# Two opening loads, up_w's first piece and x, in four transfers of 32 partitions each

## The chip, the cores and the metric

The kernel runs on the 8 cores of one Trainium2 chip, each with its own eighth of the tokens and its own copy of the weights. The metric is the device time of the slowest core in microseconds (us). Before the change it is 75.2 us, the median of 3 runs (74.94 to 75.67).

## The reference, cut to what matters

Two layers run one after the other over x of 64 sequences, 64 tokens and 256 features, in float32. The first is a gated feed-forward layer whose hidden values and second weight are quantised; the second is an adapter whose weights are made anew for each sequence from a condition vector.

```
scale = cond @ norm_w.T + 1.0
h = x * (scale[:, None, :] * rsqrt(mean(x * x) + 1e-6))
val, gate = split(h @ up_w.T)              # up_w is 2048 x 256
h = act_quant(val * gelu(gate))            # 127 steps for each token
x = h @ weight_quant(down_w).T + x         # down_w is 256 x 1024, three values
Wd_b = Wd + 0.1 * (cond @ Wdd.T + bdd)     # 128 x 256 for each of 64 sequences
Wu_b = Wu + 0.1 * (cond @ Wdu.T + bdu)     # 256 x 128 for each of 64 sequences
out = x + relu(x @ Wd_b.T + bd) @ Wu_b.T + bu
```

Wdd and Wdu together hold 65536 x 64 values, 16 MB. They are most of what a core reads.

## The kernel before, in words

A core holds 8 sequences, 512 tokens, as 4 tiles of 128 tokens. The instructions of each engine stand in a fixed order written out by hand; semaphores join them.

All loads are issued by SyncE (SP), in one order, lines 210 to 221: cond_norm (132 KB); the first of the four pieces of up_w (up_raw, 512 KB each, one row of 4 KB in each of 128 partitions); x (x_in, 512 KB, likewise 4 KB in each partition); the adapter's output bias (1 KB, one partition); the other three pieces of up_w; two chunks of generator weights (gen_w, 1 MB each, 8 KB a partition); the adapter's shared rows (0.5 MB); down_w (1 MB); and the other chunks, 16 in all, the last in three transfers. The chunks have 7 slots in SBUF: from the eighth on, `load_chunk` (line 199) first waits until TensorE has used up the slot's earlier chunk. The last four DMAs of SP store the output.

Every transfer raises its semaphore by 16 when all of it has landed. Four places wait for the two loads that the change touches: `high_up` on ScalarE (line 280) for a piece of up_w; and for x `mean_squares` on ScalarE (line 285), `residual` on VectorE (line 457) and TensorE ahead of `turn_x` (line 677).

ScalarE rounds a piece of up_w to its high part (line 282), VectorE and GpSimd take the rest (line 171). TensorE first runs 16 and 44 products on a constant tile (`warm`, line 663), with the small product for the scale between them, then turns x (line 570), and VectorE scales it (line 395) and splits it. Each of the eight `up_product` calls is 12 products of 512 columns (lines 562 to 564). Between these TensorE makes one portion of the generated weights from each chunk (`make_portion`, line 600, the products on line 612). VectorE turns each portion, GpSimd or VectorE adds the base (line 191). The adapter's products come last; its last group of columns needs the last chunk.

Of the kernel before, what the change touches and what calls it, by code (L numbers as in the profile page):

```python
# [13 lines left out]
P = 128  # L14
# [8 lines left out]
FC = FF // P  # L23
HALF = FF // 2
PIECES = 4
STEPS = 16
CHUNKS = 2 * BN // STEPS
DOWN_CHUNKS = CHUNKS // 2
# [25 lines left out]
def portions_until(matrix, end):  # L54

    return sum(matrix * BN <= c * STEPS + first < matrix * BN + end for c, first, _ in PORTIONS)

def build(nc, x_rows, cond_norm, up_w, down_w, gen_w, shared_rows, up_bias, out):
    with ExitStack() as ctx:  # L60
# [7 lines left out]
        x_in = sb("x_in", [P, TILES, D])  # L68
# [3 lines left out]
        scale_t = sb("scale_t", [P, K, LOCAL])  # L72
        up_hi = sb("up_hi", [P, PIECES, K, HALF], F32R)
        up_lo = sb("up_lo", [P, PIECES, K, HALF], F32R)
        down_q = sb("down_q", [P, FC, D], BF16)
# [31 lines left out]
        with ExitStack() as start:  # L107
            up_raw = start.enter_context(nc.sbuf_tensor("up_raw", [P, PIECES, K, HALF], F32))
            down_raw = start.enter_context(nc.sbuf_tensor("down_raw", [P, FC, D], F32))
# [21 lines left out]
        cond_norm_in, x_here, down_in, shared_in, up_bias_in = (  # L131
            sem(n) for n in ("cond_norm_in", "x_here", "down_in", "shared_in", "up_bias_in"))
        up_in = [sem(f"up_in{n}") for n in range(PIECES)]
        chunk_here = [sem(f"chunk_here{s}") for s in range(SLOTS)]
# [59 lines left out]
        @block.sync  # L194
        def _(sp):
            def load_up(n):
                sp.dma_start(up_raw[:, n], up_w[n]).then_inc(up_in[n], 16)  # L197

            def load_chunk(c):
                slot = c % SLOTS  # L200
                if c >= SLOTS:
                    sp.wait_ge(portion_made, c - SLOTS + 1)
                if c < CHUNKS - 1:
                    sp.dma_start(chunk[:, slot], gen_w[c]).then_inc(chunk_here[slot], 16)  # L204
                    return
                for (first, steps), here in zip(LAST_PIECES, last_here):
                    piece = slice(first, first + steps)
                    sp.dma_start(chunk[:, slot, piece, :], gen_w[c][:, piece, :]).then_inc(here, 16)

            sp.dma_start(cond_norm_sb[:], cond_norm).then_inc(cond_norm_in, 16)  # L210
            load_up(0)
            sp.dma_start(x_in[:], x_rows).then_inc(x_here, 16)
            sp.dma_start(up_bias_row[:], up_bias).then_inc(up_bias_in, 16)
            for n in range(1, PIECES):
                load_up(n)
            load_chunk(0)
            load_chunk(1)
            sp.dma_start(shared_sb[:], shared_rows).then_inc(shared_in, 16)  # L218
            sp.dma_start(down_raw[:], down_w).then_inc(down_in, 16)
            for c in range(2, CHUNKS):  # L220
                load_chunk(c)
            for g in range(len(GROUPS)):
                sp.wait_ge(out_made, g + 1)
                sp.dma_start(out[:, out_cols(g)], out_sb[:, out_cols(g)]).then_inc(out_stored[g], 16)
            for stored in out_stored:
                sp.wait_ge(stored, 16)
# [50 lines left out]
        @block.scalar  # L277
        def _(act):
            def high_up(n):
                act.wait_ge(up_in[n], 16)  # L280
                for k in range(K):
                    act.copy(up_hi[:, n, k, :], up_raw[:, n, k, :]).then_inc(up_hi_made, 1)  # L282

            def mean_squares(t):
                act.wait_ge(x_here, 16)
                if t:
                    act.wait_ge(squared, t)
                act.activation(square[:], x_in[:, t, :], ACT.Square, scale=D ** -0.5,
                               accum_out=meansq[:, t:t + 1]).then_inc(squared, 1)

            def gelu_half(t, half):
                act.wait_ge(gate_ready, t * 2 + half + 1)
                act.wait_ge(rms_steps, RMS_STEPS * (t // PAIRS + 1))
                if t:
                    act.wait_ge(hid_made, t * 2 + half - 1)
                act.activation(gelu[:, half, :], gate_ps[half][:], ACT.Gelu, scale=rms[:, 4, t:t + 1]  # L296
                               ).then_inc(gelu_done, 1)

            def copy_quant(t):
                act.wait_ge(quant_turned, t + 1)  # L300
                for n in range(2):
                    blocks = slice(n * FC // 2, (n + 1) * FC // 2)
                    act.copy(quant_t[:, t, blocks, :], bank_t[:, blocks, :]).then_inc(quant_copied, 1)  # L303

            def copy_x1(t):
                act.wait_ge(x1_turned, t + 1)
                act.copy(x1_t[:, t].rearrange("p k c -> p (k c)"), x1_t_ps).then_inc(x1_copied, 1)

            def high_h(t):
                act.wait_ge(h_scaled, t + 1)  # L310
                act.copy(h_hi[:, t], h_all[:, t]).then_inc(h_hi_made, 1)

            def round_hid(t):
                values = hid[:, t % 2]
                act.wait_ge(peak_steps, (t + 1) * PEAK_STEPS)
                act.activation(values, values, ACT.Identity, scale=peak[:, t, 3:4], bias=magic  # L316
                               ).then_inc(hid_rounded, 1)

            magic = numbers[:, 3:4]
            w = down_raw[:].rearrange("p c d -> p (c d)")  # L320
            act.wait_ge(numbers_made, 4)
            act.activation(weight_sum[:, 1:2], numbers[:, 0:1], ACT.Gelu).then_inc(table_loaded, 1)
            high_up(0)
            mean_squares(0)
            mean_squares(1)
            high_h(0)
            high_h(1)
            high_up(1)
            mean_squares(2)
            mean_squares(3)  # L330
            high_up(2)
            high_up(3)
            gelu_half(0, 0)
            high_h(2)
            gelu_half(0, 1)
            high_h(3)
            gelu_half(1, 0)
            round_hid(0)
            gelu_half(1, 1)
            act.wait_ge(up_bias_spread, 1)  # L340
            act.copy(up_bias_sb[:], up_bias_ps).then_inc(up_bias_made, 1)
            copy_quant(0)
            gelu_half(2, 0)

            act.wait_ge(down_in, 16)
            act.activation(down_size[:], down_raw[:], ACT.Abs, accum_out=weight_sum[:, 0:1]).then_inc(weights_summed, 1)
            round_hid(1)
            gelu_half(2, 1)

            act.wait_ge(weight_steps, 2)  # L350
            act.activation(w, w, ACT.Identity, scale=weight_sum[:, 2:3], bias=magic).then_inc(weight_steps, 1)
            copy_quant(1)
            gelu_half(3, 0)
            round_hid(2)
            gelu_half(3, 1)
            copy_quant(2)
            round_hid(3)
            copy_x1(0)
            copy_quant(3)
            copy_x1(1)  # L360
            copy_x1(2)
            copy_x1(3)
            act.wait_ge(shared_in, 16)
            for half in range(HALVES):
                cols = slice(half * TOKENS // HALVES, (half + 1) * TOKENS // HALVES)
                act.wait_ge(down_ready, half + 1)
                act.activation(down_relu[:, cols], down_ps[half][:, 0:TOKENS // HALVES], ACT.Relu, bias=down_bias).then_inc(relu_done, 1)

        @block.vector
        def _(dve):  # L370
# [79 lines left out]
            def residual(t):  # L450

                dve.wait_ge(peak_steps, t * PEAK_STEPS + 2)
                dve.tensor_scalar(factor[:, t:t + 1], peak[:, t, 1:2], weight_sum[:, 1:2], 1.0 / QMAX,
                                  ALU.mult, ALU.mult).then_inc(factor_made, 1)
                dve.wait_ge(factor_made, t + 1)
                dve.wait_ge(x_here, 16)
                dve.wait_ge(y_ready, t + 1)
                dve.scalar_tensor_tensor(out=x1[:, t, :], in0=y_ps[t], scalar=factor[:, t:t + 1], in1=x_in[:, t, :],
                                         op0=ALU.mult, op1=ALU.add).then_inc(x1_made, 1)
# [88 lines left out]
        def _(pe):  # L548
# [125 lines left out]
            last.then_inc(scale_ready, 1)  # L674
            warm(WARM[1])
            pe.wait_ge(identf_made, 1)
            pe.wait_ge(x_here, 16)
            for t in range(TILES):
                turn_x(t)
            pe.wait_ge(up_bias_in, 16)  # L680
# [61 lines left out]
def shared_layouts(np, up_w, down_w, wd, bd, wu, bu, wdd, bdd, wdu, bdu):  # L742
# [8 lines left out]
    return {  # L751
        "up_w": halves.reshape(PIECES, P, K, HALF),
        "down_w": down_w.reshape(D, FC, P).transpose(2, 1, 0),
# [44 lines left out]
```

## Time and profile before

| | before |
|---|---|
| runs | 75.67, 74.94, 75.2 us; median 75.2 us |
| profiled execution | 75.13 us |
| its slowest core (core 0) | span 73.4 us |
| spans of the 8 cores | 73.4, 72.0, 72.5, 72.0, 73.0, 72.0, 72.7, 72.1 us |
| TensorE busy on core 0 | 64.8 us (88% of the span) |
| VectorE, ScalarE, GpSimd busy | 44.7, 30.0, 22.8 us |
| DMA on core 0 | 21.72 MB, 296 GB/s over the span, 4329 packets |

The span runs from the first to the last instruction of a core. The profiled execution's time is 1.73 us above the span of its slowest core. The page's DMA share is the mean busy share of the 16 DMA engines of a core; as packets overlap and are booked whole, it can pass 1 in a short stretch. A transfer's landing is seen by when its waiter starts.

### The profile page before, as it was taken

Reading aid. Unit: us, or ns where it says so; the run is one execution under the profiler, and the core shown is the slowest. Engines: PE = TensorE matmul, PEld = TensorE weight load, DVE = VectorE, ACT = ScalarE, POOL = GpSimd, SP = SyncE. Lnnn points to the kernel's source line nnn. Section 1 sums busy time; section 2 is a strip of 40 time slices with the busy share of each in tenths; the row PEclk is TensorE's granted clock in tenths of the full one; section 3 lists DMA queues with packets and bytes.
Section 4 is the critical chain, followed back from the end, with each engine's and each line's share of the span. In section 5 each row is a group of like instructions: output and inputs, shape, how many; then the busy total and the mean of one; then the engine's idle time right before and its main releaser. Section 6 shows DMA issues by size and latency. Waiting matters only on the chain.

```text
span 73.4 us, 1365 instructions; the slowest of 8 cores (72.0 to 73.4 us)
## 1 busy us (share of the span) xinstructions
PE 64.8 (88%) x496; PEld 41.9 (57%) x497; DVE 44.7 (61%) x88; ACT 30.0 (41%) x52; POOL 22.8 (31%) x48
## 2 busy tenths in 40 slices
PE   2899999997999998999999999899999919958940
PEld 2799966672688384574837464644957105613530
DVE  2010379899949694377899695975824553075940
ACT  5204399893085169958770348542222000000000
POOL 5100748971003304012080400266970120400060
PEclk9999999999999999999999999999999999999999
DMA  0989989999899999999999999999999999987331
GB/s 5 141 223 293 284 266 366 351 250 346 302 340 326 353 375 335 340 326 344 326 339 366 353 335 348 339 326 348 344 375 331 304 331 375 322 262 294 118 107 36
DMA packets 4329, 21.72 MB, mean 296 GB/s; under 512 B 481, under 2 KB 994, under 8 KB 2274
## 3 DMA queue, kind: packets, MB, share of 16 engines
q1 hardware_dynamic: 4322, 21.63, 90.0%
q8 instruction: 4, 0.07, 0.4%
q14 instruction: 3, 0.02, 0.1%
HBM read 21.11 MB, written 0.52 MB: 295 GB/s over the span
## 4 chain that ended last, share of the span: by engine, by line
DMA 53%; PE 21%; DVE 9%; SPq 8%; issue 3%; ACT 2%; DVEq 0%
DMA chunk<-in_gen_w 53%; PE bank_g L612 7%; PE bank L562 4%; PE bank L564 3%; PE bank L563 3%; SPq L197 3%; DVE columns L472 2%; DVE quant L431 2%; ACT hid L316 2%; DVE peak L417 2%; PE bank_t L578 2%; SPq L204 2%; PE bank L589 1%; DVE last_columns L468 1%; SPq L218 1%
## 5 line engine op out<-in xcount | busy, mean ns | idle before, releaser
L191 POOL TENSOR_TENSOR w<-columns,base 128x256 f32<-128x256 f32 (+2 forms) x13 | 11.0, 852 | 39.6 <-DVE columns L472 26.7
L612 PE MATMUL bank_g<-chunk,cond_blocks 128*32 128x512 f32 (+1 forms) x128 | 16.2, 583 | 3.4 <-DMA chunk<-in_gen_w 3.4
L472 DVE STREAM_TRANSPOSE columns<-bank_g 128x512 f32<-128x512 f32 x15 | 10.7, 712 | 9.2 <-PE bank_g L612 9.0
L562 PE MATMUL bank<-up_hi,h_lo 128*128 128x512 f32 x32 | 13.3, 415 | 0.2
L564 PE MATMUL bank<-up_hi,h_hi 128*128 128x512 f32 x32 | 12.5, 392 | 0.0
L563 PE MATMUL bank<-up_lo,h_hi 128*128 128x512 f32 x32 | 12.5, 391 | 0.0
L296 ACT ACTIVATE gelu<-bank,rms 128x512 f32<-128x512 f32 x8 | 5.5, 688 | 7.9 <-PE bank L564 7.9
L562 PEld LDWEIGHTS bank<-up_hi,h_lo 128*128 128x128 f32 x32 | 6.0, 188 | 4.2 <-issue 2.5
L409 DVE TENSOR_TENSOR hid<-gelu,bank 128x512 f32<-128x512 f32 x8 | 5.5, 684 | 4.5 <-ACT gelu L296 2.6
L665 PE MATMUL bank<-dense 128*128 128x128 bf16 x60 | 6.7, 311 | 1.5 <-DVE dense L483 1.5
L612 PEld LDWEIGHTS bank_g<-chunk,cond_blocks 128*32 128x32 f32 x128 | 2.7, 108 | 8.1 <-DMA chunk<-in_gen_w 4.7
L665 PEld LDWEIGHTS bank<-dense 128*128 128x128 bf16 x60 | 6.2, 149 | 1.5 <-DVE dense L483 1.5
L564 PEld LDWEIGHTS bank<-up_hi,h_hi 128*128 128x128 f32 x32 | 6.0, 188 | 1.4
L563 PEld LDWEIGHTS bank<-up_lo,h_hi 128*128 128x128 f32 x32 | 6.0, 188 | 1.0
L282 ACT CAST up_hi<-up_raw 128x512 fp32r<-128x512 f32 x8 | 4.6, 617 | 4.5 <-DMA up_raw<-in_up_w 4.5
L171 DVE TENSOR_TENSOR up_lo<-up_raw,up_hi 128x512 fp32r<-128x512 f32 x7 | 4.6, 687 | 2.9 <-ACT up_hi L282 2.8
L303 ACT COPY quant_t<-bank_t 128x512 bf16<-128x512 bf16 x8 | 4.3, 588 | 4.9 <-PE bank_t L578 4.9
L316 ACT ACTIVATE hid<-hid,numbers,peak 128x1024 f32<-128x1024 f32 x4 | 4.9, 1234 | 0.2 <-DVE peak L424 0.2
L417 DVE TENSOR_REDUCE peak<-hid 128x1 f32<-128x1024 f32 x4 | 4.9, 1220 | 0.1
L252 POOL TENSOR_TENSOR rms<-rms,numbers 128x2 f32<-128x2 f32 x6 | 3.6, 594 | 0.5
L271 POOL TENSOR_TENSOR x_biased<-x,up_bias_sb 128x128 f32<-128x128 f32 x8 | 3.6, 482 | 0.0
L578 PEld LDWEIGHTS bank_t<-ident_b,quant 128*128 128x128 bf16 x32 | 1.8, 98 | 3.0 <-issue 2.5
(82 smaller groups left out, 74.8 us busy)
## 6 DMA issues: line engine op xcount, KB each, us to landing
chunk<-in_gen_w SPq DMA_DIRECT2D x15, 1024.0 KB, 20.9
up_raw<-in_up_w SPq DMA_DIRECT2D x4, 512.0 KB, 8.7
down_raw<-in_down_w SPq DMA_DIRECT2D x1, 1024.0 KB, 19.8
shared_sb<-in_shared_rows SPq DMA_DIRECT2D x1, 512.5 KB, 16.7
x_in<-in_x_rows SPq DMA_DIRECT2D x1, 512.0 KB, 7.2
chunk<-in_gen_w SPq DMA_DIRECT2D x1, 512.0 KB, 16.1
chunk<-in_gen_w SPq DMA_DIRECT2D x2, 256.0 KB, 16.3
out<-out_sb SPq DMA_DIRECT2D x1, 256.0 KB, 2.9
```

The costliest lines, as they stand in the source:

```text
L171: engine.tensor_tensor(up_lo[:, n, k, :], up_raw[:, n, k, :], up_hi[:, n, k, :].bitcast(F32), ALU.subtract).then_inc(made, 1)
L191: engine.tensor_tensor(w1[:, matrix, :, :, cols], made.rearrange("p n (k b) -> p b k n", k=K), shared, ALU.add).then_inc(placed, 1)
L296: act.activation(gelu[:, half, :], gate_ps[half][:], ACT.Gelu, scale=rms[:, 4, t:t + 1]).then_inc(gelu_done, 1)
L316: act.activation(values, values, ACT.Identity, scale=peak[:, t, 3:4], bias=magic).then_inc(hid_rounded, 1)
L409: dve.tensor_tensor(hid[:, t % 2, half * HALF:(half + 1) * HALF], gelu[:, half, :], val_ps[half][:], ALU.mult).then_inc(hid_made, 1)
L417: dve.tensor_reduce(top, values, AX.X, ALU.max, apply_absolute_value=True).then_inc(peak_steps, 1)
L472: dve.transpose(columns[:, q % COPIES, cols], portion_ps[q][:, cols]).then_inc(portion_turned, 1)
L562: pe.matmul(bank[:], lo, up_hi[:, piece, k, :], start=(k == 0), stop=False)
L563: pe.matmul(bank[:], hi, up_lo[:, piece, k, :], start=False, stop=False)
L564: last = pe.matmul(bank[:], hi, up_hi[:, piece, k, :], start=False, stop=(k == K - 1))
L612: last = pe.matmul(portion_ps[q][own, 0:steps * TILE], cond_blocks[:], chunk[:, slot, first:first + steps, own], start=True, stop=True, ti ...
L665: pe.matmul(banks[0][:, 0:P], dense[:, 0:P], dense[:, 0:P], start=True, stop=True)
```

## The change

The loads of up_w's first piece and of x are each issued as four transfers, of partitions 0 to 31, 32 to 63, 64 to 95 and 96 to 127. The four raise the same semaphore, so that all four waits now ask for 64 in place of 16. Each row of a partition is as long as before, and the order of the loads stays.

```
+PARTS = 4
+PART = P // PARTS
...
-            load_up(0)
-            sp.dma_start(x_in[:], x_rows).then_inc(x_here, 16)
+            for part in range(PARTS):
+                rows = slice(part * PART, (part + 1) * PART)
+                sp.dma_start(up_raw[rows, 0], up_w[0][rows]).then_inc(up_in[0], 16)
+            for part in range(PARTS):
+                rows = slice(part * PART, (part + 1) * PART)
+                sp.dma_start(x_in[rows], x_rows[rows]).then_inc(x_here, 16)
             sp.dma_start(up_bias_row[:], up_bias).then_inc(up_bias_in, 16)
...
-                act.wait_ge(up_in[n], 16)
+                act.wait_ge(up_in[n], 16 if n else 16 * PARTS)
...
-                act.wait_ge(x_here, 16)
+                act.wait_ge(x_here, 16 * PARTS)
...
-                dve.wait_ge(x_here, 16)
+                dve.wait_ge(x_here, 16 * PARTS)
...
-            pe.wait_ge(x_here, 16)
+            pe.wait_ge(x_here, 16 * PARTS)
```

## Rows read from the trace of the kernel before

**Rows 1.** Chain that ended last, core 0: start us, us, what.
```profile
49.24 17.05 DMA chunk<-in_gen_w
...
66.34 1.11 PE bank_g L612 x8
```

**Rows 2.** Waits on core 0: us in total, times, longest us.
```profile
PE bank_g L612 <- DMA chunk<-in_gen_w: 3.4, 4, 1.6
```

**Rows 3.** Busy time by stretch, core 0; the last two columns are DMA share and GB/s.
```profile
1.50:2.40 0.90, 0.90 (x10) 0.90 (x11) 0.00 (x0) 0.72 (x2) 0.54 (x2) 1.00 0.58 147
2.40:5.20 2.80, 2.55 (x20) 2.29 (x19) 0.51 (x3) 0.00 (x0) 0.00 (x0) 1.00 0.95 165
3.60:4.00 0.40, 0.40 (x2) 0.40 (x3) 0.21 (x2) 0.00 (x0) 0.00 (x0) 1.00 0.00 0
...
5.20:7.40 2.20, 2.20 (x24) 2.20 (x22) 0.15 (x1) 0.87 (x2) 0.00 (x0) 1.00 0.98 287
7.40:12.20 4.80, 4.67 (x34) 3.88 (x33) 3.04 (x8) 3.46 (x11) 3.11 (x6) 1.00 1.01 304
30.00:60.00 30.00, 28.39 (x211) 17.12 (x208) 21.28 (x39) 13.23 (x20) 10.46 (x15) 1.00 1.00 339
```

**Rows 4.** The same for core 1.
```profile
1.50:2.40 0.90, 0.90 (x10) 0.90 (x11) 0.00 (x0) 0.72 (x2) 0.54 (x2) 1.00 0.64 156
2.40:5.20 2.80, 2.80 (x22) 2.53 (x21) 0.51 (x3) 0.00 (x0) 0.00 (x0) 1.00 0.92 232
...
4.00:4.60 0.60, 0.60 (x6) 0.57 (x7) 0.17 (x1) 0.00 (x0) 0.00 (x0) 1.00 0.22 14
5.20:7.40 2.20, 2.20 (x23) 2.20 (x22) 0.69 (x1) 1.14 (x2) 0.60 (x1) 1.00 0.92 302
7.40:12.20 4.80, 4.64 (x35) 3.44 (x33) 3.38 (x8) 4.03 (x13) 3.57 (x9) 1.00 1.04 328
30.00:60.00 30.00, 29.36 (x229) 17.15 (x228) 21.41 (x38) 12.08 (x18) 10.72 (x16) 1.00 1.00 342
```

**Rows 5.** Spans and granted TensorE clock of the cores.
```profile
core 0: 73.4 us, clock 1.000
core 1: 72.0 us, clock 1.000
core 2: 72.5 us, clock 0.998
...
core 7: 72.1 us, clock 0.997
```

**Rows 6.** DMA issues of SP on core 0 in order of time: start us, us.
```profile
0.74 0.38 SPq L210 DMA_DIRECT2D cond_norm_sb<-in_cond_norm  x1
1.18 0.42 SPq L197 DMA_DIRECT2D up_raw<-in_up_w  x1
1.65 0.42 SPq L212 DMA_DIRECT2D x_in<-in_x_rows  x1
2.12 0.33 SPq L213 DMA_DIRECT2D up_bias_row<-in_up_bias  x1
2.50 1.61 SPq L197 DMA_DIRECT2D up_raw<-in_up_w  x3
```

**Rows 7.** The same in the stretch 7 to 12 us.
```profile
6.85 4.34 SPq L204 DMA_DIRECT2D chunk<-in_gen_w  x5
```

**Rows 8.** Waits of SP's DMA queue on core 0.
```profile
SPq L204 <- PE bank_g L612: 35.6, 8, 7.6
```

**Rows 9.** Instructions in order of time, core 0, 0 to 14 us.
```profile
6.53 1.14 ACT L282 CAST up_hi<-up_raw 128x512 fp32r<-128x512 f32 x2 [4.30 <-DMA up_raw<-in_up_w]
...
8.85 0.42 ACT L288 ACTIVATE square<-x_in 128x256 f32<-128x256 f32 x1 [1.19 <-DMA x_in<-in_x_rows]
...
9.14 0.61 PE L570 MATMUL bank_g<-ident,x_in 128*128 128x128 f32 x4
```

**Rows 10.** Packets, from the page.
```profile
DMA packets 4329, 21.72 MB, mean 296 GB/s; under 512 B 481, under 2 KB 994, under 8 KB 2274
```

## The prediction

> **What bounds the kernel now.** The profile is read from the end backwards. The chain of waits ends on a chunk of generator weights that lands 17.05 us after its issue, and TensorE starts on it at once [rows 1]. The transfer alone explains a fraction of that: 1.05 MB at 339 GB/s takes 3.1 us. The other 14 us are spent behind chunks issued earlier, so the DMA engines have a queue several chunks deep. The view of busy time by stretch says the same: from 30 to 60 us they are busy 1.00 of the time, at 339 GB/s on core 0 and 342 on core 1 [rows 3, 4]. TensorE, though busy, waits for chunks four times, 3.4 us in all [rows 2]. So the end is set by when the stream of loads got going, plus bytes over rate: a microsecond in which the DMA engines move nothing early on is a microsecond at the end, while a microsecond of later compute is first taken out of TensorE's waits.
>
> The start is the slow part. From 2.4 to 5.2 us core 0 moves 165 GB/s and core 1 232, together 397 of the 681 that the two move later; core 0 stands still from 3.6 to 4.0 us, core 1 nearly so from 4.0 to 4.6 [rows 3, 4]. By 7.4 us core 0 has moved 0.9 x 147 + 2.8 x 165 + 2.2 x 287 = 1.23 MB, core 1 (156, 232, 302) 1.45 MB. The 0.23 MB between them are 0.67 us at 339 GB/s, and core 0 ends 1.4 us after core 1 [rows 5]: what is lost at the start is not won back. The even cores all end late (72.5 to 73.4 us), the odd ones early (72.0 to 72.1).
>
> cond, up_w's first piece and x are 0.135 + 0.524 + 0.524 = 1.18 MB. By the same sums x's last byte moves at 7.25 us on core 0 and 6.5 on core 1. These are the marks for what follows.
>
> **Part 1: six more issues on SP.** An issue of this kind takes 0.42 us, and the next starts 0.47 us after it [rows 6]. The four parts of up_w run from 1.18 to 3.06 us, those of x to 4.94, the bias to 5.32 (0.38). Then up_w's second piece is issued at 5.32 in place of 2.50, and everything behind it up to the seventh chunk, whose issue ended at 11.19 us [rows 7], 2.8 us later. The eighth chunk's issue waits 7.6 us for its slot anyway [rows 8], so the delay ends there, with 4.8 us to spare. What hides the delay until then is the backlog. cond is issued at 0.74, and with 0.58 of the stretch to 2.4 us busy its bytes start by some 1.9, so about 1.1 us lie between an issue and its first bytes. The second piece can flow from 6.4 us: 0.85 us before core 0 runs out of x, 0.1 us before core 1 does. Within the parts 0.131 MB come every 0.47 us, 279 GB/s, above both cores' rates there. I cost it at nothing. No row has an issue of 32 partitions. The low end is the one-partition bias load, 0.38 us a step; the high end 4.34 / 5 = 0.87 us, the pace of the chunk issues from 6.85 us on [rows 7]. I take 0.47, the rows of the same tensors. From 0.57 us on, core 0 runs dry (1.18 + 8 x 0.57 + 0.38 + 1.1 = 7.2); at 0.87 it idles 2.3 us.
>
> **Part 2: six more completions.** 481 packets are under 512 bytes [rows 10], 30 transfers x 16 and one more, so a transfer ends with 16 small packets; there will be 96 more. Data rows stay as they are. The price of one more transfer comes from two stretches with transfers of different size. Core 1 moves the 0.524 MB pieces at 328 GB/s, 1.60 us each, and the 1.05 MB chunks at 342, 3.07 us each [rows 4]; 2 x 1.60 - 3.07 = 0.13 us a transfer. Core 0 (304 and 339) gives 0.35. Six are 0.8 us on core 1, 2.1 on core 0; the low end is 0, if the engines overlap them. I take core 1's, whose stretch was less disturbed, and only the share in which the engines work at their later rate, 397 / 681 = 0.58, since the rest of the start is idle or stalled: **+0.45 us**.
>
> **Part 3: where the rows land.** Each part writes 32 partitions, two rows for each of 16 DMA engines. No row of the trace shows a load of that shape. Bounds: at 165 GB/s, the slowest stretch, the 1.049 MB of the parts take 6.4 us from 2.4, to 8.8, +1.5 us on core 0; at 279, the pace of the issues, 3.8 us, to 6.2, -1.1 us. I take 0: the start is already below half rate, whatever shape is loaded.
>
> **Part 4: the waits.** All four ask for the full 64, so no engine reads a quarter early. up_w's first piece is used at 6.53 us, x at 8.85, and TensorE turns x at 9.14 [rows 9]. If x lands up to a microsecond later, ScalarE and the TensorE products behind `turn_x` start later, and the 3.4 us of waits for chunks [rows 2] shrink by as much. No cost.
>
> **Sum.** 75.13 us (core 0's span of 73.4 and 1.73 around it) + 0 + 0.45 + 0 + 0 = **75.6 us**. The profiled execution lies 0.07 us below the median of 75.2. A measurement of this kernel can tell about 1%, 0.75 us, from no change: under 74.45 is faster, over 75.95 slower.
>
> **Rivals.**
>
 It decides below 1.049 / (7.25 - 2.4) = 216 GB/s on core 0. For it: nothing is measured with fewer partitions. Against: the start moves 165 to 232 GB/s already, so part of such a limit would be hidden. Chance 0.14. The Trainium skill (SBUF — State Buffer, section "Door 1: The DMA port swizzle") holds that 32 partitions reach 8 of the 16 ports and measured 189 GB/s for them against 328 for 128 partitions; an estimate by that page is x's end at 8.0 us and 75.8 us in all. No run here shows it yet.
>
> *SP becomes the bound* (slower). If a part's issue takes midway between the break-even of 0.57 and 0.87, 0.72 us, core 0 is dry for 8 x 0.15 = 1.2 us between x and the second piece: **76.3 us**; at 0.87, 77.4. For it: the later issues did slow down to that pace. Against: those stood behind megabytes, and the first ones took 0.42. Chance 0.12.
>
> *The slow cores catch up* (faster). The time is core 0's, and core 0 lags because it stood still while core 1 moved. Parts that arrive every 0.47 us hold the leading core to 279 GB/s, where core 1 moved (0.65 - 0.01) / 2.2 = 290 outside its gap; and each engine's reads are spread differently. If the lag of 0.67 us is halved and core 0's stop of 0.4 us goes, that is -0.7 us: **74.4 us**; with the whole difference to the odd cores, -1.4, 73.7. It decides if core 0 has moved over 1.38 MB by 7.4 us (1.23 and 0.15 for the completions). For it: the alternating stops, and that even cores alone are late. Against: 279 is barely less than 290, and the difference may have nothing to do with the shape of the loads. Chance 0.29.
>
> **How the numbers follow.** The forecast has 0.45, its own range 75.0 to 76.2: 0.36 of it within 1%, 0.09 slower. The half rate and the SP bound are slower, 0.26. Of the catching up 0.22 is faster, 0.07 within 1%. So faster 0.22, same 0.43, slower 0.35. The range goes from 74.3 to 76.9; left out are the larger part of the gain (0.09), and above, the longer issues, a half rate with the completions on top and core 0's price in part 2 (0.11).
>
> **What would show it.** Part 1: the second piece's issue at about 5.3 us, and no stretch around 6.4 to 8 us with DMA share well below 1. Part 2: 577 packets under 512 bytes, and the rate from 7.4 us on as before. Part 3: core 0 above 216 GB/s from 2.4 us to the end of x. Part 4: TensorE's waits for chunks shrink if x lands later. The forecast is wrong if the second piece's issue comes after 6 us, if x lands over a microsecond later or earlier on core 0, or if the even and odd cores' spans draw level.

## The result, and the profile after

The changed kernel takes 77.03 us, the median of 6 runs (76.45 to 78.13); the kernel before took 75.9 beside it. The ratio of the comparable runs is 1.0203, 95% interval 1.0154 to 1.0252: 1.5 us slower, above the range that was predicted, with a forecast of no change. The comparisons leave out runs in which one half of the chip was disturbed, which leaves one experiment with a single run and no interval, while seven of the traces read below are of such runs (the changed kernel again and third, the first run each of SP waiting and of x's parts on ScalarE's queue, x late too, the seven idle loads issued later, and the late chunks in neighbouring partitions).

The profiled execution took 76.92 us, with core 5 the slowest. Spans and granted clock of four cores:

```profile
core 0: 74.3 us, clock 0.991
core 1: 73.1 us, clock 0.996
...
core 5: 75.1 us, clock 0.995
...
core 7: 73.8 us, clock 1.000
```

Every core is later than it was [rows 5]: core 0 by 0.9 us, core 1 by 1.1, core 7 by 1.7, and 1.4 in the mean of all 8. The end of the chain, read on core 5, is of the kind seen before [rows 1], a chunk that lands late and the products on it:

```profile
50.16 17.97 DMA chunk<-in_gen_w
68.17 1.11 PE bank_g L618 x8
```

So the question is again what the loads had moved by when. SP's issues on core 0 (start us, us):

```profile
0.74 0.38 SPq L212 DMA_DIRECT2D cond_norm_sb<-in_cond_norm  x1
1.17 1.81 SPq L215 DMA_DIRECT2D up_raw<-in_up_w  x4
3.03 1.81 SPq L218 DMA_DIRECT2D x_in<-in_x_rows  x4
4.88 0.32 SPq L219 DMA_DIRECT2D up_bias_row<-in_up_bias  x1
5.24 1.30 SPq L199 DMA_DIRECT2D up_raw<-in_up_w  x3
```

A part is issued every 0.46 us, the price of a whole load [rows 6], and the second piece of up_w at 5.24 in place of 2.50. Busy time by stretch on core 0, then core 1 (the last two columns are DMA share and GB/s):

```profile
2.40:5.20 2.80, 2.80 (x23) 2.58 (x22) 0.51 (x3) 0.00 (x0) 0.00 (x0) 1.00 1.02 192
5.20:7.40 2.20, 2.20 (x23) 2.20 (x22) 0.47 (x1) 1.14 (x2) 0.00 (x0) 1.00 1.00 212
7.40:12.20 4.80, 4.11 (x31) 3.22 (x30) 2.53 (x8) 2.44 (x8) 2.85 (x6) 1.00 1.00 211
30.00:60.00 30.00, 29.39 (x216) 17.12 (x208) 21.18 (x39) 14.34 (x21) 10.13 (x15) 1.00 0.99 342
```
```profile
2.40:5.20 2.80, 2.80 (x23) 2.58 (x22) 0.51 (x3) 0.00 (x0) 0.00 (x0) 1.00 0.96 151
5.20:7.40 2.20, 2.20 (x23) 2.20 (x22) 0.00 (x0) 0.49 (x1) 0.00 (x0) 1.00 1.11 244
7.40:12.20 4.80, 3.48 (x29) 2.67 (x28) 2.65 (x7) 3.21 (x10) 2.56 (x4) 1.00 0.96 298
30.00:60.00 30.00, 29.11 (x216) 17.27 (x216) 21.30 (x39) 13.19 (x19) 10.45 (x15) 1.00 1.00 343
```

From 30 us on nothing has changed [rows 3, 4]. The loss lies ahead of 12.2 us, and more than half of it behind 7.4 us, when the parts are nearly through (0.29 of 0.50 MB in the mean of the cores, by the table below): from 7.4 to 12.2 us core 0 falls from 304 to 211 GB/s. Yet the DMA share there is 1.00, as before (1.01). By that share the engines are not idle; some rows of 4 KB take them much longer. In the packet records of the 8 cores such a row takes 245 ns in the mean there, 203 before, with the median at 159 in both.

The table sums this up, and the experiments with it. The rates are means over the 8 cores of that view. MB is what a core moved from 2.4 to 12.2 us (the first rate by 5.0 us and the second by 4.8). The last two columns are counted in the trace's records of single packets, rows of 4 KB alone: those over 0.8 us, a core, that start from 7.4 to 12.2 us, and the median of those that start from 5.2 to 7.4, all cores together. The last row is three kernels whose opening is that of the kernel before and whose chunks are cut only later (below); it shows what an opening varies by when nothing in it is changed.

| kernel | second piece issued, core 0 | GB/s 2.4 to 7.4 | GB/s 7.4 to 12.2 | MB | rows over 0.8 us | median row, ns | ratio to before |
|---|---|---|---|---|---|---|---|
| before | 2.50 | 235 | 326 | 2.74 | 3 | 159 | 1 |
| changed | 5.24 | 193 | 266 | 2.24 | 9 | 255 | 1.020 (1.015 to 1.025) |
| changed, again | 5.25 | 185 | 267 | 2.21 | 12 | 225 | 1.014 (1.005 to 1.023) |
| changed, third | 5.24 | 188 | 282 | 2.29 | 7 | 229 | 1.011 (1.000 to 1.022) |
| strided parts | 6.73 | 177 | 245 | 2.06 | 13 | 159 | 1.036 (1.028 to 1.043) |
| two halves | 4.20 | 193 | 317 | 2.49 | 4 | 267 | 1.005 (0.995 to 1.014) |
| whole, seven idle issues | 4.54 | 211 | 307 | 2.53 | 7 | 159 | 1.014 (1.008 to 1.021) |
| whole, SP waits | 5.25 | 205 | 271 | 2.33 | 12 | 159 | 1.012 (0.994 to 1.030) |
| whole, SP waits, again | 4.89 | 204 | 289 | 2.41 | 10 | 159 | 1.008 (1.002 to 1.014) |
| whole, x late too | 4.89 | 214 | 295 | 2.49 | 9 | 159 | no interval |
| x's parts on ACT | 3.41 | 216 | 328 | 2.65 | 2 | 165 | 1.004 (0.993 to 1.014) |
| x's parts on ACT, again | 3.40 | 210 | 324 | 2.60 | 2 | 190 | 0.996 (0.991 to 1.001) |
| opening as before, three traces | 2.50 | 207 to 210 | 316 to 327 | 2.56 to 2.62 | 4 to 6 | 159 | (see the late chunks) |

The changed kernel is 0.50 MB behind at 12.2 us, 1.46 us at 342 GB/s; measured are 1.5, and 1.4 in the mean of the spans. In this pair of executions what was not moved early is paid at the end one to one. As a rule for the table that is not shown. Differences of under 0.2 MB say nothing, since openings that nobody changed lie 0.12 to 0.18 MB below the one trace of before. And the same sum misses other measured times by up to 0.7 us either way: 2.0 us against 2.7 for the strided parts, 0.4 against -0.3 for x's parts on ACT, again.

### The profile page after: what moved, and what is told of

Its sections match the earlier page's. It is cut to its first block, busy times and chain, and to the rows that moved or that the text cites. A ratio compares the mean times of both kernels' runs of the same rounds, so it can differ in the third digit from the quotient of the medians.

```text
span 75.1 us, 1372 instructions; the slowest of 8 cores (73.1 to 75.1 us)
## 1 busy us (share of the span) xinstructions
PE 65.2 (87%) x497; PEld 42.2 (56%) x497; DVE 44.8 (60%) x88; ACT 30.0 (40%) x52; POOL 22.4 (30%) x48
## 4 chain that ended last, share of the span: by engine, by line
DMA 51%; PE 20%; SPq 11%; DVE 9%; issue 4%; ACT 2%; DVEq 0%
DMA chunk<-in_gen_w 51%; PE bank_g L618 7%; PE bank L568 4%; PE bank L570 3%; PE bank L569 3%; SPq L218 2%; SPq L215 2%; SPq L206 2%; DVE columns L478 2%; DVE quant L437 2%; ACT hid L322 2%; DVE peak L423 2%; SPq L199 2%; PE bank_t L584 2%; SPq L224 1%
## 5 line engine op out<-in xcount | busy, mean ns | idle before, releaser
L193 DVE TENSOR_TENSOR w<-columns,base 128x256 f32<-128x256 f32 x5 | 3.2, 636 | 0.5
```

Source lines behind the costliest of these rows:

```text
L193: engine.tensor_tensor(w1[:, matrix, :, :, cols], made.rearrange("p n (k b) -> p b k n", k=K), shared, ALU.add).then_inc(placed, 1)
```

## The experiments

The theory: up_w's second piece, and what is queued behind it on SP, is issued too late to be ready when the parts have landed, and its rows then take long. The rivals: parts of 32 neighbouring partitions move at a lower rate; each transfer has a cost of its own.

**The shape of the parts, and their count.** Four kernels on one chip. First, the parts take every fourth partition, so that each spans the whole of SBUF:

```
-                rows = slice(part * PART, (part + 1) * PART)
+                rows = slice(part, P, PARTS)
```

> The four parts take every fourth partition (0, 4, 8, ... 124, then 1, 5, ...) in place of 32 neighbouring ones; count, bytes, issues and waits are those of the changed kernel, which ran 1.5 us over before. Shape theory (32 neighbouring partitions share half of the ways into SBUF; the rows of x then took 300 ns in the mean, 225 before): the time falls back to within 0.5 us of before, and by 7.4 us each core has moved what it moved before. Count theory (each transfer more costs some 0.25 us, whatever it writes): +1.5 us over before, as changed. Issue theory (SP's issues, 2.8 us later, starve the engines): +1.5 us too.

It is the slowest of the four, 1.036. SP's issues on core 0 tell why:

```profile
1.19 2.42 SPq L215 DMA_DIRECT2D up_raw<-in_up_w  x4
3.65 2.50 SPq L218 DMA_DIRECT2D x_in<-in_x_rows  x4
6.73 1.31 SPq L199 DMA_DIRECT2D up_raw<-in_up_w  x3
```

An issue of this form takes 0.61 us, the second piece comes at 6.73, and 2.06 MB are moved by 12.2 us. The rows of x are back at 159 ns, and it does not help: the shape is not what decides here, the later issue fits.

Then two parts of 64 partitions in place of four:

```
-PARTS = 4
+PARTS = 2
```

> Two transfers of 64 neighbouring partitions each in place of four of 32: two more transfers than before, not six. Shape theory: partitions 0 to 63 share the same half of the ways as 0 to 31, so the loss stays, +1.0 to +1.5 us over before. Count theory: a third of the loss, +0.5 us. Issue theory: the rest is issued 0.9 us later in place of 2.8, so +0.5 us or nothing.

Level, 1.005. x's rows are as long as in the changed kernel (267 ns), but with the second piece issued at 4.20 the rate from 7.4 us on is nearly back:

```profile
4.20 1.57 SPq L199 DMA_DIRECT2D up_raw<-in_up_w  x3
...
7.40:12.20 4.80, 4.31 (x30) 3.36 (x29) 2.84 (x8) 3.16 (x9) 2.67 (x5) 1.00 1.03 326
```

Then four parts cut along the row, each 1 KB in all 128 partitions (x's lines; up_w's first piece likewise):

```
-                sp.dma_start(x_in[rows], x_rows[rows]).then_inc(x_here, 16)
+                sp.dma_start(x_in[:, part], x_rows[:, part]).then_inc(x_here, 16)
```

> Four transfers each again, but cut along the row: each writes 1 KB in all 128 partitions. As many transfers and issues as in the changed kernel; packets of 1 KB, 768 more of them. Shape theory: no loss but what smaller packets cost (1 KB rows of cond took 47 ns each, four 188 against 159 ns for a row of 4 KB: 16 rows an engine, +0.5 us at most if nothing hides it). Count theory: +1.5 us and more. Issue theory: +1.5 us.

1.027 (1.014 to 1.040): rows of a quarter of the length cost as much as the changed kernel's parts, with the second piece at 5.35. It can't tell the lateness from the price of short rows.

Last, the kernel before with seven loads of 1 KB between x and the bias. Only the issue of what follows moves, to 4.54 us:

```
+            for n in range(7):
+                sp.dma_start(spare[:, n], up_bias).then_inc(spare_in, 16)
```

> The kernel before, its loads whole, with seven loads of 1 KB into a spare row issued between x and the bias: the second piece of up_w is then issued 2.7 us later, about as in the changed kernel, with nothing cut. Issue theory: +1.5 us over before, with DMA share well below 1 between 6 and 8 us. Shape theory: no change, within 0.4 us. Count theory: the seven are tiny and each runs on one engine, so +0.1 to +0.4 us.

1.014 (1.008 to 1.021), with both loads whole: the late issue and the seven small loads together cost about a microsecond. In the rate the odd cores pay (core 1 first) and the even ones do not (core 0 second), though the last core to end in that execution is core 6:

```profile
7.40:12.20 4.80, 4.80 (x34) 4.22 (x32) 2.69 (x7) 2.97 (x8) 3.16 (x6) 1.00 0.99 275
```
```profile
7.40:12.20 4.80, 4.67 (x36) 3.88 (x34) 2.50 (x7) 3.19 (x10) 2.35 (x7) 1.00 1.04 334
```

The prediction gave the odd cores the thinner margin, 0.1 us against 0.85. But the split is not shown to come from the late issue: in one of the unchanged openings cores 1 and 3 are behind as well, with 2.36 and 2.30 MB by 12.2 us against 2.70 and 2.64 on cores 0 and 2.

**Controls on other chips.** The same seven loads behind the last piece of up_w, where they delay only the chunks:

> The seven small loads of e4 again (that run: 1.4% over before), now issued after the last piece of up_w and ahead of the first chunk. As many transfers as in e4, but what is late is the first chunk: issued about 6.3 us, and the engines do not come to it before 11 us. Lead theory (after the opening the bytes of a transfer cannot move until some 2.9 us after its issue, and an issue that comes later than 2.9 us before the engines reach it leaves them waiting): no loss, within 0.3 us of before. Count theory (each more transfer costs by itself): +1.0 us as in e4.

1.017 (1.007 to 1.027), where less was expected, though the rate from 7.4 to 12.2 us is 318 GB/s. On this noisier chip the kernel before took from 76.1 to 79.7 us; the trace of the seven later loads shows no loss in the opening (2.59 MB by 12.2 us, where unchanged openings on that chip have 2.56 to 2.62), and what the time comes from stays open. It speaks against reading the seven issues of the run above as lateness alone; that such a small load has a cost of its own is not ruled out.

The changed kernel with pieces 2 to 4 on ScalarE's queue (act in place of sp for `load_up`):

> The changed kernel, its eight parts as they are, with the other three pieces of up_w issued by ScalarE's DMA queue at the start, ahead of its table load, so that no issue of them waits for the parts (the order of the bytes changes: the pieces share the engines with the parts). Lead theory: the engines always have work, so the loss of 1.5 us goes, to within 0.4 us of before, below it if the standstills of the start are filled too. Count and shape theories: +1.5 us stays, or 1.0 at least.

1.083 (1.074 to 1.091). The three pieces are now issued ahead of everything, so they share the engines with the parts, and the first piece that is needed comes last. ScalarE's first rows on core 0:

```profile
0.73 1.38 ACTq L324 DMA_DIRECT2D up_raw<-in_up_w  x3
...
12.32 1.14 ACT L286 CAST up_hi<-up_raw 128x512 fp32r<-128x512 f32 x2 [8.68 <-DMA up_raw<-in_up_w]
```

The experiment changed the order of the bytes, and tells nothing of the issue.

x whole on ScalarE's queue, with no part cut:

> The kernel before, with x, whole, issued by ScalarE's queue at about 0.8 us, ahead of its table load, in place of SP at 1.65. Lead theory: x's bytes can move from 3.7 us in place of 4.6, so the odd cores' standstill between up_w's first piece and x shrinks; -0.3 to -0.9 us. Count and shape theories: no transfer is added or changed in shape, so no change, within 0.3 us.

1.005 (1.000 to 1.010), 2.74 MB by 12.2 us, as many as before and 0.1 MB more than unchanged openings on that chip. A faster opening was to be had in issues (the second piece at 2.00 us) and brought no time. That the backlog before was already early enough would explain it, but was not tested.

**The price of the shape where the queue is deep.** Chunks 2 and 3, which move between 24 and 30 us, are cut in place of the opening loads: into four of 32 neighbouring partitions, into four of every fourth partition, and along the row into four of 2 KB. TensorE waits for all four. The first of the three:

```
+                if c in (2, 3):
+                    for part in range(4):
+                        rows = slice(part * TILE, (part + 1) * TILE)
+                        sp.dma_start(chunk[rows, slot], gen_w[c][rows]).then_inc(chunk_here[slot], 16)
```

> The kernel before, with the third and fourth chunk of generator weights (1 MB each) loaded in four transfers of 32 neighbouring partitions: six more transfers, as in the change, but far behind in the queue, some 15 us after their issue. Lead theory: no loss from the cut itself. Count theory: +1.5 us. Shape theory: if neighbouring partitions slow a transfer down as the rows of x in the changed kernel (265 ns in the middle for 4 KB, 16 engines: 247 GB/s in place of 340), the 2.1 MB take 2.3 us more, and the stretch in which they move, some 22 to 33 us, shows under 270 GB/s.

> The third and fourth chunk in four transfers each, as in e7, whose stretch from 24 to 30 us fell to 198 to 242 GB/s; here each takes every fourth partition. Shape theory: the stretch keeps over 310 GB/s and the time is within 0.5 us of before. Count theory: +2 us and more and under 250 GB/s, as in e7.

> The same two chunks in four transfers each, cut along the row: 2 KB in each of the 128 partitions. Shape theory: no loss, within 0.5 us, over 310 GB/s from 24 to 30 us. Count theory: as e7.

1.037 (1.027 to 1.047), 1.014 (1.000 to 1.027) and 1.065 (1.048 to 1.083). Core 1 from 24 to 30 us, neighbouring partitions first, then every fourth:

```profile
24.00:30.00 6.00, 5.90 (x35) 3.68 (x33) 3.94 (x9) 3.47 (x6) 2.13 (x2) 1.00 1.02 198
```
```profile
24.00:30.00 6.00, 5.71 (x40) 3.27 (x32) 3.77 (x8) 4.26 (x6) 0.86 (x1) 1.00 1.01 337
```

Over the 8 cores it is 198 to 242 GB/s against 324 to 337. Both are four transfers of the same bytes at a DMA share of 1: the count costs no rate, the place of the rows costs a third of it (224 against 329 in the mean). That agrees in size with the Trainium skill (SBUF — State Buffer, section "Door 1: The DMA port swizzle"), which gives 189 GB/s for 32 partitions from 0 and 328 for 128. Another section of that page, "Can I just issue two DMAs to hit both halves?", says that the only way to hit all ports is one transfer that spans all 128 partitions. The strided parts, 32 partitions each, differ from that: they reach 324 to 337 GB/s, where the kernel before has 322 to 359. The cut along the row gave 169 to 237 GB/s, which was not expected and is not explained.

**Late issue and cut apart.** SP waits for the scale's product ahead of the bias; both loads stay whole and early:

```
             sp.dma_start(x_in[:], x_rows).then_inc(x_here, 16)
+            sp.wait_ge(scale_made, 1)
             sp.dma_start(up_bias_row[:], up_bias).then_inc(up_bias_in, 16)
```

> The kernel before with no transfer added and none cut: SP waits ahead of the bias load until VectorE has made the scale (4.8 us), so the second piece of up_w is issued at some 5.2 us, as in the changed kernel (5.24 to 5.31). Lead theory (bytes move only some 2.9 us after an issue): the second piece moves from 8.1 us, the engines are through with x by 6.5 (odd cores) to 7.3 us (even), so +0.7 to +1.6 us over before, with rates under 200 GB/s around 7 to 8 us. Shape and count theories: no change, within 0.3 us.

And the changed kernel with x's four parts on ScalarE's queue, ahead of its table load, so that all eight parts stay and SP issues the second piece at 3.4 us:

```
-                sp.dma_start(x_in[rows], x_rows[rows]).then_inc(x_here, 16)
+                act.dma_start(x_in[rows], x_rows[rows]).then_inc(x_here, 16)
```

> The changed kernel with the four parts of x issued by ScalarE's queue at the start (e8, x whole there, cost 0.5%); SP issues the second piece of up_w at some 3.4 us in place of 5.3. All eight parts and their shape stay. Lead theory alone: what is left is e8's, 0.3 to 0.5 us over before. Shape theory alone: +1.5 us as changed, or more. Both at work: between, +0.7 to +1.2 us.

The intervals, 0.994 to 1.030 and 0.993 to 1.014, were too wide, so both ran again in five rounds on one chip with the changed kernel and a fourth, in which cond is issued after x:

> The changed kernel again, unaltered, beside the three others of this job, so that all are compared with the same runs of before. All theories: 1.5 to 2.5% over before (+1.1 to +1.9 us), and from 7.4 to 12.2 us some 265 GB/s in the mean of the cores, where before had 326.

> e12 again (eight parts, those of x issued by ScalarE's queue, the second piece of up_w by SP at 3.4 us), beside the changed kernel. Lead theory: within 0.7% of before, at least 1% under the changed kernel, and over 310 GB/s from 7.4 to 12.2 us. Shape and count theories: level with the changed kernel.

> e9 again (loads whole, SP waits until 4.8 us, the second piece issued at 5.2 us), whose interval reached from -0.6 to 3.0%. Lead theory: +0.8 to +1.8% over before, 255 to 290 GB/s from 7.4 to 12.2 us. Shape and count theories: no change, within 0.4%.

> The kernel before with cond issued after x, so that up_w's first piece and x are issued 0.44 us earlier. Lead theory: x's bytes may move from some 4.1 us in place of 4.6, and the gap ahead of them on the odd cores starts and ends earlier: -0.2 to -0.5 us, if the even cores gain too. Shape and count theories: no change. A loss is possible in all if the small product for the scale, which needs cond, comes too late for the scaling of x (9.5 us): it does not, by some 3 us.

Changed 1.014, with x's parts on ScalarE's queue 0.996, whole with a late second piece 1.008 (intervals in the table). The changed kernel and its twin with x's parts elsewhere do not overlap. Core 0 of the twin, its issues and its rate (the share and GB/s last):

```profile
0.73 1.83 ACTq L324 DMA_DIRECT2D x_in<-in_x_rows  x4
...
3.40 1.53 SPq L199 DMA_DIRECT2D up_raw<-in_up_w  x3
...
7.40:12.20 4.80, 4.15 (x39) 3.58 (x37) 1.48 (x4) 2.51 (x8) 1.38 (x2) 1.00 1.02 331
```

Eight parts with their shape and their completions cost nothing measurable in this order of issue. The twin changes two things at once, though: the second piece comes 1.85 us earlier, and x's parts 2.3 us earlier and beside those of up_w. The kernels of the next section look at x's share. Late issue alone, with no part, shows on core 0 as

```profile
4.89 1.29 SPq L197 DMA_DIRECT2D up_raw<-in_up_w  x3
...
7.40:12.20 4.80, 3.35 (x24) 3.01 (x22) 1.59 (x4) 2.26 (x8) 1.75 (x3) 1.00 0.97 301
```

and costs 0.6 us (0.1 to 1.1), about half of the changed kernel's 1.1 on this chip; these two intervals overlap. cond after x is 1.008 (1.003 to 1.013), no gain where one was expected; why it is slower with 2.71 MB by 12.2 us stays open.

**The other half.** In the changed kernel x too is issued later. Whole loads, with x issued as late as its parts were, against the changed kernel on the same chip:

```
+            sp.wait_ge(cond_norm_in, 16)
             sp.dma_start(x_in[:], x_rows).then_inc(x_here, 16)
+            sp.wait_ge(scale_made, 1)
```

> The kernel before with every load whole, but SP waits for cond_norm to land (about 3.4 us) ahead of x's issue, and for the scale (about 5 us) ahead of the bias and up_w's second piece: x is issued in the middle of the stretch in which the changed kernel issues x's four parts (3.02 to 4.87 us), the second piece when it issues it, and no load is cut. If the changed kernel's loss is only lateness, x's and that of what follows, this kernel shows all of it: 1.014 to 1.020 of before, with some 2.2 to 2.3 MB a core moved from 2.4 to 12.2 us. If half of the loss comes from the cut itself, it stays where the late second piece alone stands, at 1.004 to 1.011 and some 2.4 MB.

> The changed kernel beside e17 on the same chip: 1.010 to 1.022 of before by every theory, and some 2.2 MB a core from 2.4 to 12.2 us. Lateness alone: within 0.006 of the kernel with late whole loads. A cost of the cut itself: 0.006 to 0.012 above it.

The times do not tell them apart: one run of 76.31 us against a median of 75.42 before, and 1.011 (1.000 to 1.022). The bytes point to a difference: 2.49 MB against 2.29, 0.6 us at 341 GB/s. The chip of the runs above gave the same 0.20 MB (2.41 against 2.21), little more than unchanged openings differ by. Issue and landing of x on core 0 with whole, late loads (the landing view's last column is us from issue to landing):

```profile
3.14 0.33 SPq L213 DMA_DIRECT2D x_in<-in_x_rows  x1
...
x_in<-in_x_rows SPq DMA_DIRECT2D x1, 512.0 KB, 5.1
```

x lands at 8.2 us. In the kernel before, issued at 1.65, it needed 7.2 us and landed at 8.9. The other even cores use it earlier too, by up to 0.8 us, and the odd ones 0.1 to 0.7 us later. So x's own lateness costs little here, and what the changed kernel loses beyond the late second piece is most likely the cut: its rows of x take 255 ns in the median, whole ones 159. That is argued from bytes and not shown in time. Counted from the 2.74 MB of before, late issue with whole loads is 0.21 to 0.41 MB (four traces) and the changed kernel 0.45 to 0.53 (three traces); counted from an unchanged opening of the other chip, each is 0.12 to 0.18 less. The shares in time are not settled.

## Why the prediction was wrong

**Part 1 failed: it put the late second piece at nothing, and that is the term that cost time.** The price of an issue was right, 0.46 us, and so was the second piece's issue, 5.24. The nothing rested on margins of 0.85 and 0.1 us, and these on 1.1 us from an issue to its first bytes. Measured were 0.6 us (0.1 to 1.1) for a late second piece with whole loads (issued at 4.89), and the changed kernel's 1.014 fell to 0.996 where SP issues the second piece at 3.40 and x's parts go by ScalarE's queue.

The 1.1 us came from cond, the first load of all, issued when the engines had nothing else to do. Landings on core 0 of the changed kernel:

```profile
up_raw<-in_up_w SPq DMA_DIRECT2D x4, 128.0 KB, 3.5
x_in<-in_x_rows SPq DMA_DIRECT2D x4, 128.0 KB, 4.4
cond_norm_sb<-in_cond_norm SPq DMA_DIRECT2D x1, 132.0 KB, 2.4
```

A load of cond's size lands 1.1 to 2.0 us later once others are under way; how much of that is time behind the others, the view does not tell. In the packet records the second piece's first rows (the 257th row of 4 KB on a core) start at 7.45 to 8.0 us on the 8 cores, 2.2 to 2.7 us after its issue, not at 6.4. In the kernel before, issued 2.7 us earlier, they start at 6.55 to 7.54. Taken as the lead, 2.2 to 2.7 us would turn the margins of 0.85 and 0.1 us into losses of 0.2 to 1.5.

That the longer lead is the mechanism is not shown, and two figures speak against it as the whole. Rows that started earlier still move until 7.7 to 9.1 us, so the engines had other work. And with two halves, where the second piece is issued at 4.20 and no loss is measured, its first rows start no sooner, at 7.6 to 8.0 us. What differs comes after that: 266 GB/s from 7.4 to 12.2 us against 317, and 9 rows a core over 0.8 us against 4. On core 0 the rate is still 147 GB/s from 9.6 to 10.8 us (249 before), over 3 us after the last piece of up_w was issued. Why rows that are issued late take long stays open.

The rival with SP as the bound had the right term, the second piece behind x, and its price of 1.2 us was near the measured 1.5, but for reasons that did not come about: no part's issue took 0.72 us, and by the shares below no core ran dry.

The sign given for a late issue was wrong too. From 6.4 to 8 us as a whole the share is 0.93 to 1.20 on the 8 cores (0.91 to 1.06 before), while the rate is 195 to 262 GB/s (285 to 351 before). The share stays near 1 and the rate falls; from 7.4 to 12.2 us rows over 0.8 us take 0.74 us of every engine's time, against 0.21 before and 0.12 in the twin with the second piece early.

**Part 2 was too dear.** The small packets came as counted:

```profile
DMA packets 4425, 21.72 MB, mean 289 GB/s; under 512 B 577, under 2 KB 1090, under 8 KB 2370
```

but one takes 9 ns in the packet records, and the kernel with x's parts on ScalarE's queue has all 96 more and is level. The 0.45 us were the price of something else in those two stretches. That the forecast was nearer to the measured time than the bare sum would have been is chance.

**Part 3 was wrong in the changed kernel, right where the second piece is early.** Core 0 moved 201 GB/s from 2.4 to 7.4 us, below the 216 from which the half-rate rival decides. That mark does not tell the rivals apart: the strided parts, whose rows are short, moved 177 in the mean of the cores, and unchanged openings 207 to 210. The rival's mechanism is real: 224 GB/s for chunks in a backlog, 329 with strided partitions. Its price, 1.3 us from the parts' bytes alone, is not what happened on core 0: x's last byte moves at 7.65 us by the rates of the view, 0.4 after the old mark, not at 8.6. On core 1 it moves 1.2 us after its mark of 6.5. But such a delay of the parts alone is not the loss: two halves move no more by 7.4 us than the changed kernel (193 GB/s both), and neither they nor the eight parts with an early second piece lose anything that was measured. Rows of 4 KB from 2.4 to 7.4 us take 245, and 212 and 236 ns in the median in these, 180 to 228 in the three traces of the changed kernel.

**Part 4 held: the waits do not set the end, though its sign came on some cores only.** First uses on core 0:

```profile
6.21 1.14 ACT L288 CAST up_hi<-up_raw 128x512 fp32r<-128x512 f32 x2 [3.98 <-DMA up_raw<-in_up_w]
9.12 0.42 ACT L294 ACTIVATE square<-x_in 128x256 f32<-128x256 f32 x1 [1.77 <-DMA x_in<-in_x_rows]
...
9.23 0.63 PE L576 MATMUL bank_g<-ident,x_in 128*128 128x128 f32 x4 [0.55 <-DMA x_in<-in_x_rows]
```

up_w's first piece is used 0.3 us earlier, x 0.3 later, and TensorE turns x 0.1 later [rows 9]. On core 1 x is used 1.9 us later, at 9.54 in place of 7.64, and turned 1.4 later. TensorE's waits for chunks on core 0 go from 3.4 us [rows 2] to

```profile
PE bank_g L618 <- DMA chunk<-in_gen_w: 2.5, 2, 1.6
```

But over the 8 cores they grow, from 2.6 to 2.9 us in the mean: every core still waits for chunks, so the stream of loads and not TensorE sets the end.

The rival in which the slow cores catch up did not come about: core 0 had moved 1.13 MB by 7.4 us (0.9 x 135 + 2.8 x 192 + 2.2 x 212 kB), not over 1.38. The split into late even and early odd cores that it built on belongs to that one execution: in a later run of the same kernel, of 75.29 us, the even cores took 72.5 to 72.7 us and the odd ones 71.8 to 73.4. What did hold is the frame: DMA sets the end, and a loss in the opening is not won back.

## What to carry to other kernels

Where the stream of loads sets the end, look first at when each queue issues its next large load, and keep that well ahead of the last byte of what moves now. Here an issue at 5.24 us, 0.85 and 0.1 us early by the lead of the first load, was too late, and issues at 3.40 and 4.20 were not. The first load of a program shows too small a lead: read it from loads of like size issued while others are under way. Cutting these loads cost nothing that was measured (0.996, 0.991 to 1.001) where another queue took the extra issues. In a deep queue, cut into parts that spread over all partitions, and into whole rows rather than pieces of rows (329 GB/s, against 224 for neighbouring partitions and 208 for pieces of rows).

## What the runs showed of the hardware

- DMA engines can look busy while they move little: in the changed kernel the DMA share is 1.00 on core 0 from 7.4 to 12.2 us while the rate falls from 304 to 211 GB/s, with single rows of over 0.8 us where most take 0.16.
- An issue for every fourth partition takes 0.61 us, for 32 neighbouring ones 0.46.
- In a backlog, transfers of 32 neighbouring partitions moved 224 GB/s in the mean of the cores, of 32 strided ones 329, and transfers of 2 KB rows in 128 partitions from 169 to 237.
- Most cores move next to nothing for some 0.4 us or more between 3 and 5 us, before the change and after it. The longest stretch in which no data packet starts is 0.5 us in the mean of the cores before, 0.6 to 0.7 in the unchanged openings, and 1.1 in each of the three traces of the changed kernel. Where x goes by ScalarE's queue, or cond is issued after x, there is none between 3.4 and 4.6 us, but some cores have one later: with cond third, core 4 starts no data packet for 1.3 us from 4.9 us on. Core 5 from 3.4 to 4.2 us, changed and then with cond third:

```profile
3.40:4.20 0.80, 0.77 (x4) 0.80 (x4) 0.25 (x2) 0.00 (x0) 0.00 (x0) 1.00 0.00 0
```
```profile
3.40:4.20 0.80, 0.00 (x0) 0.00 (x0) 0.00 (x0) 0.15 (x1) 0.00 (x0) 1.00 1.04 353
```

That the gap is not there brings no time: cond third was 1.008, x on ScalarE's queue 1.005. What makes it was not tried.
